# Cross-attention and expert block on one core: x of the first pair first, transposed context sums, last sums per batch, a new order

## The chip, the core and the metric

The kernel runs on one core of a Trainium2 chip. It has five engines that run their own instruction streams and wait for each other on semaphores: PE (TensorE, matmuls; its weight loads are shown apart as PEld), DVE (VectorE), ACT (ScalarE), POOL (GpSimd) and SP (SyncE, which issues DMAs). The metric is the time of one execution on the device in microseconds (us), as the median of several runs.

## The reference

Eight batches of 100 tokens with 256 features go through a transformer block with attention to themselves, attention to a context of 361 positions, and a feed-forward part; then through an expert layer in which each of 16 experts takes its 12 best tokens of each batch, beside a shared expert. All in float32. Cut to what matters:

```python
# attention block, x1 = layernorm(x)
z = self_attn(x1, Wq1, Wk1, Wv1)
x1 = layer_norm(x1 + z, ln1_g, ln1_b)
Q = x1 @ Wq2
K, V = context @ Wk2, context @ Wv2
energy = einsum('bqd,bkd->bqk', Q, K)          # then masked by length
z = einsum('bqk,bkd->bqd', softmax(energy / sqrt(DK)), V)
x1 = layer_norm(x1 + z, ln2_g, ln2_b)
z = relu(x1 @ fc1_w + fc1_b) @ fc2_w + fc2_b
x = x + layer_norm(x1 + z, ln3_g, ln3_b)
# expert layer, h = layernorm(x); scores = softmax(h @ gate_w.T)
topk_w, topk_idx = top_k(scores per batch and expert, 12)
x_tok = take(h, topk_idx)
eo = (gelu(x_tok @ Wg.T) * (x_tok @ Wu.T)) @ Wd.T * topk_w
out = zeros.at[topk_idx].add(eo)
shared = (gelu(h @ Ws_g.T) * (h @ Ws_u.T)) @ Ws_d.T
x = x + out + shared
```

## The kernel before

The batches are worked on in four pairs (unit j is pair j; where a step runs once per batch, unit b is the batch). Every step is a small function per engine, and four tables, `TENSOR_ORDER`, `SCALAR_ORDER`, `VECTOR_ORDER` and `POOL_ORDER`, say word for word in which order each engine runs its steps; `name.unit@bank` in the first also says which of eight PSUM banks the product takes. Before a product takes a bank, PE waits until the last reader of the bank's former holder is done (`LAST_READER`). Each function waits for its inputs on `done[...]`, and an engine that waits holds up everything behind it in its table.

The steps that the change and the prediction speak of:

- Start. SP loads the first two small weights (512 KB), x pair by pair, the constants (identity, masks, vectors) in one DMA between them, and then the rest. `st0`, `rs0` (GpSimd's rstd) and `nm0` normalise a pair; `xT` turns it on PE and ACT copies it (`xTc`); `m1` is the product of two weights (copied by `m1c`), `gT` uses both, `v` and `e1` follow. `const` clears a buffer on DVE and spreads constants into `bcol` and `bsel`. `keep` and the warm-up are products of zeros.
- Cross attention. `e2` is the energies of a batch, `cnt2`, `len2`, `mask2` and `exp2` the masked exponentials, `p2T` turns them (copy `p2Tc`). `u` (line 526) multiplies them with the context, tokens in the rows; `uc` (line 776) scales by 1/sum on ACT; `uT` turns u on PE (line 430, four transposes a pair) and ACT copies it (line 715); `z2` multiplies by a weight; `sum2` adds the residual on DVE (line 1016) and takes the statistics; `rs2`, `nm2` and `x2T` lead to the feed-forward products `f1` and `f2`, then `sum3`, `nm3`, `x3`, `st4`, `nm4` and `hT`. `x1a`, `x2a`, `x3m` and `xb` are GpSimd's multiplications and additions of row vectors.
- Shared expert: `shG` and `shU` (eight of each) need `hlo` of both pairs; `gel`, `hs`, `hsh` and `hsl` between them and `sd`. `lg` is the gate's product. `bc`, `sel`, `ga0` and `ga1` gather the chosen tokens.
- Routed experts: `G`, `U`, `hET` and `D` per expert on PE, `wh` casts and `wl` splits of the weights, `gelE`, `hE`, `hEh`, `hEl` and `eo` around them; SP moves each result into `eo_all` (`d_mv`).
- End: `scat` adds up per pair, first the experts 0 to 7 (units 0 to 3), then 8 to 15 (units 4 to 7); `fin` adds each to `xres` on DVE (line 1066), and SP stores a pair after its second `fin`.

Of the kernel before, what the change touches and what calls it, by code (L numbers as in the profile page):

```python
# [83 lines left out]
f2.1@0 uT.3@3 z2.3@7 x2T.2@4 keep.3@1 f1.2@2 hT.0@6 f2.2@5 x2T.3@3 keep.4@0 keep.5@1 f1.3@4 lg.0@7 keep.6@2 hT.1@6
f2.3@0 lg.1 shG.0@3 shU.0@1 shU.1@5 shG.1@4 shU.2@2 shG.2@6 shU.3@0 hT.2@3 shG.3@1 hT.3@4 lg.2 lg.3 keep.7@6 shG.4@5
shG.5@3 shU.4@4 scT.0@1 shU.5@6 shG.6@7 shU.6@2 bc.0@0 shU.7@1 bc.1@5 bc.2@3 shG.7@4 ga0.0@0 ga0.1@7 sd.0@5 ga1.0@6
ga0.2@2 ga1.1@4 bc.3@0 col.0@1 sd.1@3 ga1.2@7 ga0.3@6 slot.0@0 ga1.3@2 sd.2@4 sd.3@1 G.0@7 U.0@6 G.1@2 hET.0@0 U.1@5
D.0@7 G.2@6 U.2@0 hET.1@2 G.3@5 hET.2@7 D.1@6 U.3@0 G.4@2 D.2@6 U.4@5 hET.3@7 G.5@0 U.5@2 hET.4@6 D.3@7 G.6@5 U.6@0
# [6 lines left out]
m1c.0 xTc.0 xTc.1 gTc.0 xTc.2 gTc.1 exp1.0 p1Tc.0 vc.0 exp1.1 gTc.2 p1Tc.1 vc.1 xTc.3 m2c.0 x1Tc.0 gTc.3 g2Tc.0 x1Tc.1
vc.2 exp1.2 p1Tc.2 exp2.0 exp1.3 g2Tc.1 p1Tc.3 vc.3 exp2.1 shi.0 p2Tc.0 x1Tc.2 p2Tc.1 g2Tc.2 shi.1 exp2.2 uc.0 exp2.3
# [1227 lines left out]
```

## Time and profile before

| | us |
|---|---|
| median of 3 runs | 220.19 |
| lowest and highest | 219.58, 220.52 |
| the profiled execution | 219.51 |
| its span, first to last instruction | 217.7 |

The profile shows one execution. Times in it count from the span's start. Part 1 of its page is each engine's busy time, part 2 the same in 40 slices in tenths, part 4 the chain of work that ended last, part 5 groups of equal instructions and part 6 the DMAs. Matmuls overlap at their ends, which are modelled; in the chain of part 4 a row of n matmuls lasts from its start to what follows, so that its length by n is the step from one to the next.

### The profile page before, as it was taken

The page shows a single profiled execution, that of the slowest core. Times are in us where ns is not written, and L with a number is a line of the kernel's source. Part 1 is how long each engine was busy: PE and PEld are TensorE (multiplying, and loading weights), DVE is VectorE, ACT ScalarE, POOL GpSimd, SP SyncE. Part 2 cuts the span into 40 slices and gives each one's busy share as a digit, 9 for nine tenths or more (in the row PEclk, how much of TensorE's full clock was granted, in tenths as well). Part 3 has the DMA queues.
Part 4 walks back from the last instruction along what each step waited for, and adds up shares of the span by engine and source line. Part 5 has one row for each costly group of instructions (what it writes and reads, how often), then busy time and mean ns, then how long its engine had stood idle before and what let it go on. Part 6 is the DMA issues. An engine that isn't in the chain of part 4 may idle for free.

```text
span 217.7 us, 3705 instructions
## 1 busy us (share of the span) xinstructions
PE 207.3 (95%) x1239; PEld 169.5 (78%) x1239; DVE 163.4 (75%) x407; ACT 126.6 (58%) x237; POOL 95.5 (44%) x86
## 2 busy tenths in 40 slices
PE   7899999999999988999999999999999999999891
PEld 3598887767677856789999997787788777877770
DVE  0746779998886867689897978986968698855382
ACT  2135355655636333624977724988999799897200
POOL 0330471739646678546052000147254645586200
PEclk9999999999999999999999999999999999999999
DMA  5999999500004370000006305997989996822104
GB/s 155 302 416 413 407 421 418 239 2 0 2 3 154 137 281 8 3 0 0 2 3 236 152 0 187 356 307 262 331 300 309 351 308 232 260 73 59 36 18 151
DMA packets 10195, 39.70 MB, mean 182 GB/s; under 512 B 1152, under 2 KB 4288, under 8 KB 7872
## 3 DMA queue, kind: packets, MB, share of 16 engines
q1 hardware_dynamic: 10176, 39.46, 51.1%
q8 instruction: 10, 0.16, 0.4%
q14 instruction: 9, 0.07, 0.1%
HBM read 37.06 MB, written 0.82 MB: 174 GB/s over the span
## 4 chain that ended last, share of the span: by engine, by line
PE 75%; DVE 10%; ACT 4%; issue 4%; DMA 3%; POOL 2%; SPq 0%; ACTq 0%; DVEq 0%
PE psum L532 14%; PE psum L534 14%; PE psum L533 14%; PE psum L458 8%; PE psum L444 6%; PE psum L669 3%; DMA xres<-in_x 3%; PE psum L621 2%; PE psum L526 2%; PE psum L645 2%; PE psum L430 2%; DVE st L910 1%; PE psum L470 1%; DVE nz L937 1%; PE psum L502 1%
## 5 line engine op out<-in xcount | busy, mean ns | idle before, releaser
L1257 POOL TENSOR_TENSOR we_lo<-we,whi 128x1024 fp32r<-128x1024 f32 x16 | 41.6, 2608 | 59.4 <-ACT whi L848 59.4
L848 ACT CAST whi<-we 128x1024 fp32r<-128x1024 f32 x48 | 49.3, 1049 | 9.7 <-PE psum L534 9.7
L1165 DVE TENSOR_TENSOR we_lo<-we,whi 128x1024 fp32r<-128x1024 f32 x32 | 40.1, 1285 | 1.4 <-ACT whi L848 1.3
L532 PE MATMUL psum<-whi,xgh 128*96 128x512 f32 x64 | 25.8, 404 | 0.0
L534 PE MATMUL psum<-whi,xgl 128*96 128x512 f32 x64 | 25.2, 394 | 0.0
L533 PE MATMUL psum<-we_lo,xgh 128*96 128x512 f32 x64 | 25.2, 393 | 0.0
L1216 POOL TENSOR_SCALAR ve<-mv 100x2 f32<-100x2 f32 x20 | 7.6, 380 | 33.1 <-DVE mv L913 33.0
L444 PE MATMUL psum<-featA,wsm 128*128 128x200 f32 x96 | 18.4, 338 | 0.7 <-ACT featA L725 0.7
L532 PE MATMUL psum<-whi,hTh 128*96 128x256 f32 x64 | 18.2, 284 | 0.0
L534 PE MATMUL psum<-whi,hTl 128*96 128x256 f32 x64 | 18.0, 281 | 0.0
L533 PE MATMUL psum<-we_lo,hTh 128*96 128x256 f32 x64 | 17.9, 280 | 0.0
L444 PEld LDWEIGHTS psum<-featA,wsm 128*128 128x128 f32 x96 | 16.0, 190 | 2.3 <-ACT featA L725 2.1
L1178 DVE TENSOR_TENSOR x_all<-probs,psum 96x512 f32<-96x512 f32 x16 | 10.9, 678 | 6.3 <-ACT probs L858 5.4
L1183 DVE TENSOR_TENSOR hTl<-psum,hTh 128x384 fp32r<-128x384 f32 x16 | 8.9, 554 | 8.2 <-ACT hTh L870 8.0
L1217 POOL TENSOR_TENSOR rstd<-ve,nhalf 100x2 f32<-100x2 f32 x20 | 14.3, 715 | 1.7
L920 DVE TENSOR_SCALAR rn_all<-rn_all,mv,rstd 100x256 f32<-100x256 f32 x24 | 9.1, 423 | 6.6 <-POOL rstd L1217 6.6
L534 PEld LDWEIGHTS psum<-whi,xgl 128*96 128x96 f32 x64 | 10.3, 161 | 4.5
L533 PEld LDWEIGHTS psum<-we_lo,xgh 128*96 128x96 f32 x64 | 10.4, 162 | 3.1
L532 PEld LDWEIGHTS psum<-whi,xgh 128*96 128x96 f32 x64 | 10.3, 162 | 3.1
L725 ACT ACTIVATE featA<-psum,cst 128x200 f32<-128x200 f32 x16 | 7.4, 517 | 8.6 <-PE psum L430 8.6
L532 PE MATMUL psum<-hhi,we_lo 128*128 128x400 f32 x32 | 11.6, 361 | 0.5 <-DVE hlo L1040 0.5
L532 PEld LDWEIGHTS psum<-whi,hTh 128*96 128x96 f32 x64 | 10.3, 162 | 1.2 <-DVE hTl L1183 0.8
(153 smaller groups left out, 513.0 us busy)
## 6 DMA issues: line engine op xcount, KB each, us to landing
we<-in_w_moe SPq DMA_DIRECT2D x16, 1024.0 KB, 7.4
we<-in_w_moe SPq DMA_DIRECT2D x16, 512.0 KB, 5.5
region<-in_ctx_tok SPq DMA_DIRECT2D x2, 768.0 KB, 15.4
we<-in_ctx_tok SPq DMA_DIRECT2D x2, 768.0 KB, 21.3
...
```

The costliest lines, as they stand in the source:

```text
L444: last = mm(ps[:, 2 * m * T:2 * (m + 1) * T], w[:, k, m * P:(m + 1) * P], rhs[:, k, pair_cols(j)], start=(k == 0), stop=(k == KD - 1))
L458: last = mm(ps[0:T, i * D:(i + 1) * D], lhs[:, k, toks(2 * j + i)], w[:, k, :], start=(k == 0), stop=(k == KD - 1))
L532: mm(ps, a_hi, b_hi, start=first, stop=False)
L533: mm(ps, a_hi, b_lo, start=False, stop=False)
L534: return mm(ps, a_lo, b_hi, start=False, stop=last)
L848: nc.scalar.copy(whi[e % 2][:, cols], we[:, e % RING, cols]).then_inc(done["wh" + part], 1)
L920: last = v_.tensor_scalar(dst[:, b, :], src[:, b, :], mv[:, n, b, 0:1], rstd[:, n, b, :], ALU.subtract, ALU.mult)
L1165: v_.tensor_tensor(we_lo[:, e % RING, cols], we[:, e % RING, cols], whi[e % 2][:, cols].bitcast(F32), ALU.subtract).then_inc(done["wl" + p ...
L1178: v_.tensor_tensor(hE[:, e % 2, :], gel[0:SLOTS, e % 2, :], bank("U", e)[0:SLOTS, 0:F], ALU.mult).then_inc(done["hE"], 1)
L1183: v_.tensor_tensor(hTl[:, e % 2, :], bank("hET", e)[:, 0:KF * SLOTS], hTh[:, e % 2, :].bitcast(F32), ALU.subtract).then_inc(done["hEl"], 1)
L1217: g_.tensor_tensor(rstd[:, n, pair(j), :], ve[:, n, pair(j), :], nhalf[:], ALU.pow).then_inc(done[f"rs{n}"], 1)
L1257: g_.tensor_tensor(we_lo[:, e % RING, cols], we[:, e % RING, cols], whi[e % 2][:, cols].bitcast(F32), ALU.subtract).then_inc(done["wlD"], 1)
```

## The change

- SP loads x of the first pair ahead of everything. The constants go by ACT's queue in two DMAs, the identity (`d_ident`, for which the first transpose waits) and the rest (`d_cst`).
- `u`, `uc` and the transposes of `u` are gone. `uT` multiplies context by exponentials with the features in the rows at once; `sum2` scales by 1/sum on DVE, one instruction per batch.
- The last half's sums are taken per batch (`late` on PE, `last` on DVE) instead of per pair; the last pair is stored per batch, the last batch by ACT's queue.
- All four order tables and the banks are new.

```diff
-m1.0@0 keep.0@1 keep.1@2 keep.2@3 xT.0@4 xT.1@5 gT.0@6 gT.1@7 e1.0@1 xT.2@0 v.0@2 len1.0 e1.1@3 v.1@4 xT.3@5 len1.1
+keep.0@0 m1.0@1 xT.0@2 keep.1@3 keep.2@4 gT.0@5 xT.1@6 v.0@7 e1.0@0 gT.1@1 len1.0 xT.2@3 v.1@2 e1.1@4 p1T.0@5 gT.2@6
...
+            def load_x(j):
+                sp.dma_start(xres[:, pair(j), :], xv[:, pair(j), :]).then_inc(d_x[j], 16)
+
+            load_x(0)
             sp.dma_start(wsm[:, 0:2], w_small[:, 0:2]).then_inc(d_w1, 16)
-            for j in range(PAIRS):
-                sp.dma_start(xres[:, pair(j), :], xv[:, pair(j), :]).then_inc(d_x[j], 16)
-                if j == 1:
-                    sp.dma_start(cst[:], consts).then_inc(d_cst, 16)
+            for j in range(1, PAIRS):
+                load_x(j)
...
-            for j in range(PAIRS):
-                sp.wait_ge(done["fin"], PAIRS + j + 1)
+            for j in range(PAIRS - 1):
+                sp.wait_ge(done["last"], 2 * j + 2)
                 sp.dma_start(ov[:, pair(j), :], xres[:, pair(j), :]).then_inc(d_out, 16)
-            sp.wait_ge(d_out, 16 * PAIRS)
+            sp.wait_ge(done["last"], B - 1)
+            sp.dma_start(ov[:, B - 2:B - 1, :], xres[:, B - 2:B - 1, :]).then_inc(d_out, 16)
+            sp.wait_ge(d_out, 16 * (PAIRS + 1))
...
-                        eng.wait_ge(d_cst, 16)
+                        eng.wait_ge(d_ident, 16)
...
-            def u_(j):
+            def uT_(j):
 
                 eng.wait_ge(done["p2Tc"], 2 * j + 2)
-                ps = take_bank(eng, "u", j)
+                ps = take_bank(eng, "uT", j)
                 for i in range(2):
                     b = 2 * j + i
-                    for c in range(KS):
-                        last = mm(ps[0:T, i * D:(i + 1) * D], p2T[:, b % 4, c, :], context(j)[0][:, i, c, :],
-                                  start=(c == 0), stop=(c == KS - 1))
-                last.then_inc(done["u"], 1)
+                    for k in range(KD):
+                        c0 = (2 * k + i) * T
+                        for c in range(KS):
+                            last = mm(ps[:, c0:c0 + T], context(j)[0][:, i, c, k * P:(k + 1) * P], p2T[:, b % 4, c, :],
+                                      start=(c == 0), stop=(c == KS - 1))
+                last.then_inc(done["uT"], 1)
...
-            def scat(n):
-
-                hf, j = n // PAIRS, n % PAIRS
+            def scat(j):
+
                 for r in range(2):
-                    eng.wait_ge(d_mv[r], 16 * (hf + 1) * (HALF // 2))
+                    eng.wait_ge(d_mv[r], 16 * (HALF // 2))
...
+            def late(b):
+
+                if b == 0:
+                    eng.wait_ge(done["wsel"], 1)
+                    for r in range(2):
+                        eng.wait_ge(d_mv[r], 16 * HALF)
+                ps = take_bank(eng, "late", b)
+                mm(ps[0:T, 0:D], wsel[:, 1, b, :], eo_all[:, 1, b, :],
+                   start=True, stop=True).then_inc(done["late"], 1)
...
+            nc.scalar.dma_start(cst[:, C_IDENT:C_CAUSAL], consts[:, C_IDENT:C_CAUSAL]).then_inc(d_ident, 16)
+            nc.scalar.dma_start(cst[:, C_CAUSAL:], consts[:, C_CAUSAL:]).then_inc(d_cst, 16)
...
-            def uc(j):
-
-                eng.wait_ge(done["u"], j + 1)
-                eng.wait_ge(done["inv2"], j + 1)
-                for i in range(2):
-                    b = 2 * j + i
-                    last = act(u[:, b, :], bank("u", j)[0:T, i * D:(i + 1) * D], ACT.Copy,
-                               scale=rinv[:, 1, b:b + 1])
-                last.then_inc(done["uc"], 1)
...
+            eng.wait_ge(done["last"], B)
+            nc.scalar.dma_start(out.rearrange("b t d -> t b d")[:, B - 1:B, :],
+                                xres[:, B - 1:B, :]).then_inc(d_out, 16)
...
+            def sum2(j):
+                eng.wait_ge(done["inv2"], j + 1)
+                eng.wait_ge(done["z2"], j + 1)
+                eng.wait_ge(done["x1a"], j + 1)
+                for i in range(2):
+                    b = 2 * j + i
+                    last = v_.scalar_tensor_tensor(rn[:, 0, b, :], bank("z2", j)[0:T, i * D:(i + 1) * D],
+                                                   rinv[:, 1, b:b + 1], x1[:, b, :], ALU.mult, ALU.add)
+                then(last)
+                stats(2, j, rn[:, 0], "sum2")
...
+            def last(b):
+                eng.wait_ge(done["late"], b + 1)
+                eng.wait_ge(done["fin"], b // 2 + 1)
+                v_.tensor_tensor(xres[:, b, :], bank("late", b)[0:T, 0:D], xres[:, b, :],
+                                 ALU.add).then_inc(done["last"], 1)
```

What this makes of the order is shown at three places; a row is line, operation, output and inputs, the output's shape and a count of equal neighbours.

DVE at the start, before: statistics (`st0`, lines 910 and 913) and normalisation (`nm0`, line 920) of x.

```order
L1197 MEMSET cnt 128x8
L910 BN_STATS st<-xres 100x6 x2
L913 BN_AGGR mv<-st 100x2 x2
L910 BN_STATS st<-xres 100x6 x2
L913 BN_AGGR mv<-st 100x2 x2
L920 TENSOR_SCALAR xn<-xres,mv,rstd 100x256 x4
```

DVE at the start, now, with `const` as the rows of `cross`, `bcol` and `bsel`:

```order
L1220 MEMSET cnt 128x8
L996 MEMSET cross 100x4x23
L998 CAST bcol<-cst 128x8
L999 CAST bsel<-cst 128x800
L920 BN_STATS st<-xres 100x6 x2
L923 BN_AGGR mv<-st 100x2 x2
L930 TENSOR_SCALAR xn<-xres,mv,rstd 100x256 x2
L920 BN_STATS st<-xres 100x6 x2
L923 BN_AGGR mv<-st 100x2 x2
L930 TENSOR_SCALAR xn<-xres,mv,rstd 100x256 x2
```

`const` moved ahead of x, and the second pair's statistics behind the first pair's normalisation.

PE around the third and fourth pair's sums, before: `u` is line 526, the transposes of u and of the normalised tokens line 430, `z2` and `f2` line 458, `f1` line 444.

```order
L526 MATMUL psum<-we,p2T 100x256 x6
L458 MATMUL psum<-wsm,featB 100x256 x4
L430 MATMUL psum<-cst,rn_all 128x100 x8
L515 MATMUL psum<-cst,cross 128x100 x6
L458 MATMUL psum<-wsm,uT 100x256 x4
L444 MATMUL psum<-featA,wsm 128x200 x4
L526 MATMUL psum<-we,p2T 100x256 x6
L458 MATMUL psum<-wsm,featB 100x256 x4
L430 MATMUL psum<-cst,rn_all 128x100 x4
L458 MATMUL psum<-wsm,uT 100x256 x4
```

The same place now, `uT` being line 532:

```order
L532 MATMUL psum<-p2T,we 128x100 x12
L512 MATMUL psum<-cnt,ones 100x1
L462 MATMUL psum<-wsm,featB 100x256 x4
L519 MATMUL psum<-cst,cross 128x100 x3
L462 MATMUL psum<-wsm,uT 100x256 x4
L434 MATMUL psum<-cst,rn_all 128x100 x4
L519 MATMUL psum<-cst,cross 128x100 x3
L448 MATMUL psum<-featA,wsm 128x200 x4
L692 MATMUL psum<-warm 128x512 x2
L462 MATMUL psum<-wsm,featB 100x256 x4
L532 MATMUL psum<-p2T,we 128x100 x12
L434 MATMUL psum<-cst,rn_all 128x100 x4
```

Six products of 256 columns became twelve of 100; the fourth pair's sums moved from between `f1.1` and `f2.1` to behind `f2.1`, with a `keep` in their old place.

DVE at the end, before: the last `hEl` and `fin` with one `y` among them.

```order
L1178 TENSOR_TENSOR x_all<-probs,psum 96x512
L1183 TENSOR_TENSOR hTl<-psum,hTh 128x384
L1066 TENSOR_TENSOR xres<-psum,xres 100x512 x10
```

DVE at the end, now, with `last` as line 1102:

```order
L1206 TENSOR_TENSOR hTl<-psum,hTh 128x384
L1087 TENSOR_TENSOR xres<-psum,xres 100x512 x4
L1102 TENSOR_TENSOR xres<-psum,xres 100x256 x6
L1087 TENSOR_TENSOR xres<-psum,xres 100x512
L1102 TENSOR_TENSOR xres<-psum,xres 100x256 x2
```

The last four sums became eight of half the size, and one sum of the first half moved between the sixth and the seventh.

## Rows read from the trace of the kernel before

**Rows 1.** The page, parts 1 and 2: busy us (share) xinstructions; PE in slices.

```profile
PE 207.3 (95%) x1239; PEld 169.5 (78%) x1239; DVE 163.4 (75%) x407; ACT 126.6 (58%) x237; POOL 95.5 (44%) x86
PE   7899999999999988999999999999999999999891
```

**Rows 2.** Busy time by stretch: length, busy us (instructions) per engine, clock, DMA, GB/s.

```profile
0.00:8.00 8.00, 6.81 (x20) 3.60 (x21) 2.11 (x9) 1.45 (x2) 0.96 (x7) 1.00 0.73 198
...
80.00:100.00 20.00, 18.27 (x110) 15.55 (x109) 15.45 (x41) 7.46 (x15) 12.37 (x16) 1.00 0.08 32
...
160.00:180.00 20.00, 20.00 (x125) 16.05 (x124) 17.06 (x18) 17.82 (x26) 10.63 (x5) 1.00 0.95 323
```

**Rows 3.** The chain that ended last, short products on PE: start, length, line, count.

```profile
16.51 0.79 PE psum L470 x8
...
23.76 0.70 PE psum L470 x8
...
73.50 2.59 PE psum L526 x12
...
77.82 0.36 PE psum L430 x4
...
89.50 0.63 PE psum L574 x8
...
114.98 1.30 PE psum L621 x8
```

**Rows 4.** Groups of weight loads by line and shape: busy us, mean ns, idle before.

```profile
L444 PEld LDWEIGHTS psum<-featA,wsm 128*128 128x128 f32 x96 | 16.0, 190 | 2.3 <-ACT featA L725 2.1
...
L430 PEld LDWEIGHTS psum<-cst,xn 100*128 100x128 f32 x32 | 3.4, 140 | 1.9 <-DVE xn L920 1.5
L470 PEld LDWEIGHTS psum<-featA,featB 128*100 128x100 f32 x32 | 3.3, 168 | 0.2
```

**Rows 5.** Groups of DVE's instructions by line and shape, with the same columns.

```profile
L1165 DVE TENSOR_TENSOR we_lo<-we,whi 128x1024 fp32r<-128x1024 f32 x32 | 40.1, 1285 | 1.4 <-ACT whi L848 1.3
...
L1007 DVE SCALAR_TENSOR_TENSOR rn_all<-psum,rinv,xn 100x256 f32<-100x256 f32 x8 | 3.5, 476 | 1.4 <-PE psum L492 1.3
...
L1016 DVE TENSOR_TENSOR rn_all<-psum,x_all 100x512 f32<-100x512 f32 x4 | 2.7, 687 | 0.0
...
L989 DVE CAST bsel<-cst 128x800 bf16<-128x800 f32 x1 | 0.6, 566 | 0.0
```

**Rows 6.** The chain that ended last, 69 to 83 us: start, length, what.

```profile
69.72 0.41 ACT uT L715
70.18 1.97 PE psum L458 x8
...
81.10 0.94 ACT featA L725 x2
```

**Rows 7.** Timeline of the first 11 us; in brackets idle time and its releaser.

```profile
2.01 0.37 SPq L367 DMA_DIRECT2D cst<-in_consts  x1
...
6.04 0.75 DVE L910 BATCH_NORM_STATS2 st<-xres 100x6 f32<-100x256 f32 x2 [4.78 <-DMA xres<-in_x]
...
9.09 0.56 PE L430 MATMUL psum<-cst,xn 100*128 100x100 f32 x4
...
10.83 2.90 PE L444 MATMUL psum<-featA,wsm 128*128 128x200 f32 x16
```

**Rows 8.** The page, part 6: DMA issues, KB each, median us to landing.

```profile
xres<-in_x SPq DMA_DIRECT2D x4, 200.0 KB
...
wsm<-in_w_small SPq DMA_DIRECT2D x1, 512.0 KB, 4.3
cst<-in_consts SPq DMA_DIRECT2D x1, 362.0 KB, 6.1
```

**Rows 9.** Timeline of the end, 207 to 217.7 us.

```profile
207.96 5.34 PE L669 MATMUL psum<-rn_all,wsel 96*100 96x256 f32 x24
...
213.34 0.69 DVE L1066 TENSOR_TENSOR xres<-psum,xres 100x512 f32<-100x512 f32 x1 [0.17 <-PE psum L669]
```

More of the change, by code:

```diff
@@ L84 @@
[L84 to L88, printed above, removed]
@@ new lines @@
+len1.1 z1.0@7 xT.3@3 m2.0@0 p1T.1@1 v.2@2 z1.1@5 e1.2@4 x1T.0@7 gT.3@0 g2T.0@3 len1.2 e1.3@6 x1T.1@1 e2.0@7 e2.1@5
+len2.0 p1T.2@0 len1.3 g2T.1@3 z1.2@2 v.3@4 p1T.3@1 len2.1 p2T.0@0 e2.2@7 z1.3@6 p2T.1@3 x1T.2@2 e2.3@1 len2.2 g2T.2@4
+len2.3 uT.0@5 e2.4@0 p2T.2@3 x1T.3@2 z2.0@4 len2.4 e2.5@6 p2T.3@7 g2T.3@1 p2T.4@5 len2.5 uT.1@2 e2.6@3 z2.1@0 p2T.5@7
+len2.6 x2T.0@1 e2.7@5 f1.0@4 uT.2@2 len2.7 f2.0@6 p2T.6@1 z2.2@7 x2T.1@0 p2T.7@3 f1.1@4 keep.3@2 f2.1@5 uT.3@1 x2T.2@6
+z2.3@0 keep.4@3 f1.2@2 hT.0@7 keep.5@4 f2.2@5 x2T.3@1 lg.0@6 keep.6@3 f1.3@0 hT.1@4 f2.3@2 lg.1 shG.0@7 shU.0@1
@@ new lines @@
+shU.1@3 shG.1@5 shG.2@0 shU.2@4 shU.3@2 hT.2@7 shG.3@1 hT.3@5 lg.2 lg.3 keep.7@0 shU.4@3 shG.4@7 shG.5@5 scT.0@4
+shG.6@1 shU.5@0 shU.6@6 bc.0@2 bc.1@4 shG.7@7 bc.2@5 ga1.0@3 bc.3@1 ga0.0@2 ga1.1@4 ga0.1@0 ga0.2@5 sd.0@2 ga1.2@7
+ga1.3@3 shU.7@6 ga0.3@1 col.0@0 slot.0@5 sd.1@6 sd.2@4 sd.3@1 G.0@0 U.0@7 G.1@2 hET.0@5 U.1@3 D.0@0 G.2@7 hET.1@2
+U.2@5 G.3@3 D.1@0 hET.2@7 G.4@2 U.3@5 D.2@3 hET.3@0 U.4@7 G.5@5 D.3@2 hET.4@3 U.5@0 U.6@7 G.6@5 hET.5@0 D.4@3 G.7@2
+hET.6@5 U.7@7 D.5@0 U.8@2 hET.7@5 D.6@3 G.8@7 U.9@0 D.7@5 hET.8@6 G.9@7 G.10@3 U.10@2 D.8@7 hET.9@6 G.11@0 U.11@3
@@ L93 @@
+hET.10@5 G.12@2 hET.11@0 D.9@3 U.12@6 G.13@7 D.10@2 hET.12@5 D.11@3 U.13@6 G.14@0 hET.13@7 U.14@6 D.12@2 hET.14@5
+D.13@0 G.15@3 U.15@7 hET.15@6 D.14@2 D.15@4 scat.0@5 scat.1@0 keep.8@3 keep.9@7 scat.2@6 scat.3@2 late.0@4 late.1@5
+late.2@3 late.3@0 late.4@7 late.5@1 late.6@6 late.7@4
 """
 SCALAR_ORDER = """
[L95 to L96 removed]
@@ L118 @@
-hE.14 wlG.15 wlU.15 hEl.14 hE.15 hEl.15 y.2 fin.0 fin.1 y.3 fin.2 fin.3 fin.4 fin.5 fin.6 fin.7
+const.0 st0.0 nm0.0 st0.1 nm0.1 st0.2 nm0.2 cnt1.0 mask1.0 st0.3 cnt1.1 inv1.0 nm0.3 mask1.1 sum1.0 inv1.1 nm1.0
+sum1.1 cnt1.2 nm1.1 mask1.2 cnt2.0 cnt1.3 inv1.2 mask2.0 cnt2.1 mask1.3 sum1.2 mask2.1 nm1.2 inv2.0 cnt2.2 inv1.3
+cnt2.3 sum1.3 mask2.2 mask2.3 nm1.3 cnt2.4 mask2.4 slo.0 cnt2.5 sum2.0 slo.1 mask2.5 cnt2.6 inv2.1 nm2.0 sum2.1
+mask2.6 inv2.2 cnt2.7 slo.2 slo.3 nm2.1 mask2.7 sum3.0 nm3.0 sum2.2 x3.0 st4.0 nm2.2 sum3.1 inv2.3 nm4.0 nm3.1 sum2.3
@@ L119 @@
+hE.9 wlG.11 wlU.11 hE.10 wlG.12 hE.11 hEl.9 wlU.12 wlG.13 wlU.13 hEl.10 hE.12 hEl.11 wlU.14 wlG.14 hE.13 hEl.12 hEl.13
+hE.14 wlG.15 wlU.15 y.2 hEl.14 hE.15 hEl.15 fin.0 fin.1 y.3 fin.2 last.0 last.1 last.2 last.3 last.4 last.5 fin.3
+last.6 last.7
 """
 POOL_ORDER = """
-rs0.0 rs0.1 rs0.2 rs0.3 rs1.0 x1a.0 rs1.1 x1a.1 rs1.2 x1a.2 xb.0 rs1.3 x1a.3 xb.1 xb.2 xb.3 rs2.0 x2a.0 rs2.1 x2a.1
+rs0.0 rs0.1 rs0.2 rs0.3 rs1.0 x1a.0 rs1.1 x1a.1 rs1.2 x1a.2 rs1.3 x1a.3 xb.0 xb.1 xb.2 xb.3 rs2.0 x2a.0 rs2.1 x2a.1
@@ L695, in _ @@
                       shG=shared_up("shG", 0), shU=shared_up("shU", 1), sd=sd, lg=lg, scT=scT, bc=bc, col=col,
-                      ga0=gather("ga0", 0), ga1=gather("ga1", 1), G=expert_up("G", 0), U=expert_up("U", 1), hET=hET, D=down, slot=slot, scat=scat, keep=keep)
+                      ga0=gather("ga0", 0), ga1=gather("ga1", 1), G=expert_up("G", 0), U=expert_up("U", 1), hET=hET, D=down, slot=slot, scat=scat, late=late, keep=keep)
             for name, unit in tensor_order:
```

82 lines of the change are left out of this document (33 added, 49 removed), and 2 rows, old and new, of the table LAST_READER.

## The prediction, made before the change was timed

> **What bounds the kernel now.** I read the page's busy shares first, then its 40 slices, then busy time by stretch, then the chain of waits, and last the timelines of the first 12 us, of the two products that are rewritten, and of the end. PE is busy for 95% of the span and at 9 in all but six slices [rows 1]. From 160 to 180 us it has no idle time at all; from 80 to 100 us it is busy 18.27 of 20 us, while DVE has 4.5 us free and ACT over 12 [rows 2]. So PE's own work sets the time almost everywhere. The places where it does not are the first 11 us (x arrives, is normalised, transposed), the waits of the last pairs in the attention part, where ACT stands on the chain between two products [rows 6], and the last 4.4 us after PE's last product [rows 9]. An edit is worth what it takes from PE, or from those places; what it does to ACT, DVE or GpSimd elsewhere counts only if one of them becomes late.
>
> **The context sums (on PE, the large term).** Before, a pair costs `u` and then the transpose `uT`: 12 matmuls of 256 columns in 2.59 us and four transposes in 0.36, as the chain shows them, without overlap [rows 3]. Four pairs: 11.8 us. After, `uT` is made at once: 12 products a pair, each of 100 columns over a weight tile of 128 columns, in the two passes that a float32 product shows here (6 products were 12 matmuls), so 24 matmuls a pair and 96 in all. What does one step cost? No row has 128 weight columns of float32 under so short a stream. With 100 weight columns and 100 streamed, 8 take 0.70 to 0.79 us, a step of 0.088 to 0.099 [rows 3]. The telling row is the gate's product (line 574): only 16 columns stream, and still 8 take 0.63, a step of 0.079 us [rows 3]. So it is the weight load that sets the pace of short products, not the stream. A float32 load of 100 columns is on record with 168 ns, one of 128 with 190 [rows 4]: 22 ns more. I add them to 0.089, the middle of 0.079 and 0.099, and take 0.111 us. 96 x 0.111 = 10.6, so PE is relieved of 1.2 us. The ends: the transposes, which also load 128 columns, step by 0.36/4 = 0.090 (8.6 us, -3.2), but their load is on record with 140 ns only [rows 4], so they may be a cheaper kind; and 128-column loads under 192 streamed columns step by 1.30/8 = 0.163 (15.6 us, +3.8) [rows 3]. I stay near the middle because the load rows differ by 22 ns, not by 74.
>
> A rule speaks for the cheap end. The Trainium skill, "TensorE: Matmul & The Clock Gate", section "Step-by-step: what each phase is for", says that the next weights are loaded while the current matmul streams, so that a load hides. If it hid here, the stream of 100 columns would set the step, as at the cheap end above. The gate's row does not bear that out for streams this short, so I give that case a chance below and do not take it.
>
> **What leaves ACT and enters DVE.** ACT loses `uc` and DVE takes the scaling into `sum2`: two instructions of 476 ns instead of one of 687 [rows 5], 4 x 0.265 = +1.06 us in all. DVE has 4.5 us free in the busiest of these stretches [rows 2], so only the last pair's 0.27 can stand on the path to the shared experts. One hop (wait, `uc`, wait) less between the sums and `z2` shortens a pair's latency.
>
> **The waits of PE there.** The `uT` copy of pair 2 stood on ACT behind two exponentials, and the third `z2` started 0.46 us after that copy began [rows 6]; its copy now stands ahead of them: about -0.3. `f1.2` waited behind the affine copy of 0.94 us; now `z2.3`, 8 matmuls like that third `z2` (1.97 us), stands between `x2T.2` and `f1.2` and covers it: -0.9. `f2.2` waited in the same way for the copy of `f1.2`; `keep.5` now covers about half of that. Against these: `u.3` used to fill the same two kinds of wait of pair 1, and now only `p2T.7` and `keep.3` stand there, which opens about 0.9 and 0.5. With DVE's 0.27 the balance is -0.4; I allow -1.5 to +1.5, because normalising the last pairs goes DVE, GpSimd, DVE, GpSimd, and all four of GpSimd's `xb` now stand between `x1a.3` and `rs2.0`.
>
> **The start.** x of pair 0 is issued first, but DVE now begins with `const.0`, which waits for the constants. So `st0.0` starts when both are there and the 0.57 us broadcast [rows 5] plus 0.1 is done. Before, x was used at 6.04 us and the first transpose ran at 9.09: 3.05 us later [rows 7]. The first 512 KB took 4.3 us to land; the constants, issued at 2.01, took 6.1, behind 912 KB [rows 7, 8]; that is 8.1 us. In the new order 200 KB of x and 362 KB of constants come first on two queues, nearly what that first load carried, so about 5.1 to 5.4 us; `st0.0` then starts at 5.9, hardly before. `gT.0` no longer stands behind `xT.1`: it needs the first transpose (8.95), its copy and `m1c`, so about 10.2 instead of 10.83. But DVE now waits out GpSimd's rstd before it begins pair 1, so the second transpose comes 3.05 us after the first, where before it was through by 10.83, and the keeps and `v.0` have to fill that. Net -0.2; from -1.0 (constants at 4.5, if the two queues do not hinder each other) to +1.8 (constants at 7.2: the 8.1 us of before, less one pair of x that no longer goes ahead of them).
>
> The Trainium skill, "DMA: Bandwidth & Descriptors", section "Issuing engines are not separate DMA queues", says that loads issued by several engines share the same DMA engines and save the issue time only. By it ACT's queue brings the constants no sooner than their share of the bytes allows. The trace has loads from SP alone and cannot show it.
>
> **The experts.** The routed experts keep their products, in nearly the same order, on a PE without idle time [rows 2]. In the shared part `shU.7` moves behind `sd.0` and most gathers. `sd.2` needs `hs.7`, `hsh.7` and `hsl.7`, and `wlG.0` now stands between them on DVE; the cover is `ga0.3`, `col`, `slot` and `sd.1` on PE. I cost it at nothing; if that cover is too short, `sd.2` waits by about that one weight split, 1.3 us [rows 5].
>
> **The end.** The last eight sums take as many PE steps as the four they replace (16 matmuls), so PE still ends near 213.3 [rows 9]. On DVE `fin.3`, 0.69 us [rows 9], now stands between `last.5` and `last.6`: two sums of 256 columns after it (I take 0.42 each, from 0.687 for 512 and 0.476 for a dearer one of 256) end at 214.4, where `fin.7` ended at 214.03. From there the span still ran 3.7 us for 200 KB [rows 9]; the last store is now half that, and at the 198 GB/s of the first 8 us [rows 2] 100 KB are 0.5 us less. Net -0.1, from -0.6 to +0.4.
>
> **Sum.** -1.2 - 0.4 - 0.2 - 0.1 = -1.9 us. The profiled execution took 219.51 us (span 217.7), so 217.6; the median, 220.19, lies 0.68 higher, which gives 218.3 us.
>
> **Rivals.** (1) *Loads hide*: the step is 0.090, 96 of them 8.6 us, and the sum is -3.2 - 0.4 - 0.2 - 0.1 = -3.9: 216.3 us. For it: the transposes. Against: the gate's step. (2) *The constants gate DVE*: they land at 7.2, the first transpose is later than before, +1.8 in place of -0.2: 220.3 us. For it: they landed 6.1 us after issue before. x first is then of no use, and the change does not do what it says. (3) *The vector chain eats the gain*: the late `rs2.0` and the longer `sum2` make `x2T` wait, +1.5 in place of -0.4: 220.2 us. For it: every normalisation on DVE waits for GpSimd's rstd. Against: DVE's free time [rows 2]. (4) *Loads do not overlap at 128 columns*: the step is 0.163, PE gets 3.8 us more work, 220.19 + 3.8 - 0.7 = 223.3 us: slower. It decides above (11.8 + 0.7)/96 = 0.130 us a step. For it: 190 ns a load. Against: 100-column loads of 168 ns step by 0.079. (5) *The waits close* (-1.5 and a start of -1.0): 216.4 us.
>
> **How the numbers follow.** Forecast 0.42, (1) 0.16, (2) 0.14, (3) 0.10, (4) 0.05, (5) 0.13. A measurement of this kernel tells about 0.5% from no change, 1.1 us: faster is below 219.1, slower above 221.3. The forecast's own bounds reach past 219.1 in some 2 of 10. Faster: 0.34 + 0.16 + 0.13 + 0.02 = 0.65; slower: 0.05 and a few parts of (2) and (3), 0.09; same 0.26. The range leaves out (4) and the far ends of (1) and (5): 215.9 to 220.6.
>
> **What would show it.** In the new profile the `uT` matmuls in a row: 24 in about 2.7 us is right, 2.2 is rival (1), 3.9 is rival (4). The first `st` row of DVE near 5.9 us with a wait on the constants ahead of it; after 7 it is (2). The first shared product near 92 us, where it was at 93.8. PE's digits staying at 9 from there. The last sum of DVE 0.3 us later within its stretch, and the span's end 3.2 us after it. The prediction is wrong if PE shows new waits of more than 1 us in the expert part.

## The result, and the profile after

The changed kernel takes 218.93 us (median of 20 runs, 217.65 to 220.71), the kernel before 219.52 (20 runs, 218.77 to 220.67): the two medians are 0.6 us apart. The ratio on record for these runs is 0.9948, 95% interval 0.9925 to 0.997, some 1.1 us faster. The forecast was 1.9 us. The profiled execution took 218.38 us with a span of 216.6, where it was 219.51 and 217.7. The small gain hides two large steps of opposite sign: between the two profiles the start lost 2.0 us and the attention part won 2.9.

The page of the changed kernel, parts 1, 2 and 4, answers to [rows 1]:

```profile
span 216.6 us, 3761 instructions
...
PE 206.1 (95%) x1271; PEld 170.2 (79%) x1271; DVE 167.8 (77%) x415; ACT 123.7 (57%) x229; POOL 95.6 (44%) x86
...
PE   7599999999999799999999999999999999999892
...
PE 87%; DVE 3%; DMA 3%; issue 2%; ACT 2%; POOL 0%; DVEq 0%; ACTq 0%; POOLq 0%
```

Part 4 of the page before, for comparison:

```profile
PE 75%; DVE 10%; ACT 4%; issue 4%; DMA 3%; POOL 2%; SPq 0%; ACTq 0%; DVEq 0%
```

PE's second slice fell from 8 to 5, and the two 8s in slices 15 and 16 became 9s, with a new 7 in slice 14. On the chain PE has 87% where it had 75, and DVE 3% where it had 10: the waits for DVE in the attention part are nearly gone.

The timeline of the first 13 us answers to [rows 7] (start, length, engine, line; in brackets idle time and its releaser):

```profile
7.27 0.17 DVE L998 CAST bcol<-cst 128x8 bf16<-128x8 f32 x1 [5.79 <-DMA cst<-in_consts]
...
7.84 0.75 DVE L920 BATCH_NORM_STATS2 st<-xres 100x6 f32<-100x256 f32 x2
...
10.88 0.56 PE L434 MATMUL psum<-cst,xn 100*128 100x100 f32 x4 [1.82 <-DVE xn L930]
...
12.14 1.06 PE L448 MATMUL psum<-featA,wsm 128*128 128x200 f32 x5
```

DVE stands until 7.27 for the constants; statistics start at 7.84 (before 6.04), the first transpose at 10.88 (9.09), `gT.0` at 12.14 (10.83).

The chain that ended last, the context sums (L532) and the last pairs, answers to [rows 3] and [rows 6]:

```profile
45.97 2.76 PE psum L532 x24
...
64.54 2.65 PE psum L532 x24
...
71.81 0.52 ACT featA L742
72.36 1.64 PE psum L448 x8
74.03 0.75 ACT featB L742 x2
74.82 1.97 PE psum L462 x8
76.79 2.67 PE psum L532 x24
79.48 0.50 ACT uT L732
80.03 1.97 PE psum L462 x8
82.00 0.43 PE psum L692 x2
82.43 1.37 PE psum L448 x8
```

24 products in 2.65 to 2.76 us, a step of 0.110 to 0.115. ACT stands on the chain ahead of `f1.1` and `f2.1` (72.36, 74.82), where it did not before, and no longer ahead of `f1.2` (82.43): `z2.3` and a `keep` now cover its copy.

Groups by line and shape, for [rows 4] and [rows 5]: the new load of 128 columns, and the new `sum2`.

```profile
L532 PEld LDWEIGHTS psum<-p2T,we 128*128 128x128 f32 x48 | 5.7, 192 | 0.1
...
L1028 DVE SCALAR_TENSOR_TENSOR rn_all<-psum,rinv,x_all 100x256 f32<-100x256 f32 x8 | 3.5, 476 | 0.5 <-issue 0.5
```

Busy time by stretch (length, then busy us of PE, PEld, DVE, ...), first before, then after:

```profile
44.00:60.00 16.00, 15.26 (x82) 11.35 (x83) 13.78 (x44) 9.44 (x24) 10.70 (x12) 1.00 0.00 1
```

```profile
44.00:60.00 16.00, 16.00 (x107) 13.36 (x106) 13.64 (x43) 7.95 (x21) 12.07 (x12) 1.00 0.01 2
...
160.00:180.00 20.00, 20.00 (x122) 16.00 (x121) 16.35 (x18) 18.57 (x27) 11.22 (x5) 1.00 0.98 321
```

The waits from 44 to 60 us are gone, and the expert part is as full as in [rows 2]. The end, for [rows 9]:

```profile
208.81 3.62 PE L685 MATMUL psum<-rn_all,wsel 96*100 96x256 f32 x16
...
211.95 0.68 DVE L1087 TENSOR_TENSOR xres<-psum,xres 100x512 f32<-100x512 f32 x1
212.73 0.76 DVE L1102 TENSOR_TENSOR xres<-psum,xres 100x256 f32<-100x256 f32 x2
213.18 0.30 SPq L404 DMA_DIRECT2D out<-xres  x1
213.52 0.57 ACTq L902 DMA_DIRECT2D out<-xres  x1
```

Two points on PE cut each trace at the same places: the transpose `x1T.0`, by which the same products (but for zeros) are done in both orders, and the first shared product, `shG.0`. From PE's timelines (us), of all kernels but e11, which leaves out parts of the sums, and e6, which stands at its place below:

| kernel | first transpose | x1T.0 | shG.0 | between | span | ratio (interval) |
|---|---|---|---|---|---|---|
| before | 9.09 | 26.90 | 93.78 | 66.88 | 217.7 | 1 |
| after | 10.88 | 28.85 | 92.86 | 64.01 | 216.6 | 0.9948 (0.9925-0.997) |
| e1_const_later | 8.90 | 26.75 | 90.78 | 64.03 | 214.4 | 0.9805 (0.9763-0.9847) |
| e2_sums_alone | 9.98 | 27.78 | 94.59 | 66.81 | 218.6 | 1.0032 (0.9998-1.0066) |
| e3_before_const_first | 12.04 | 31.21 | 98.10 | 66.89 | 221.8 | 1.0196 (1.015-1.0242) |
| e4_one_queue | 10.80 | 30.20 | 94.23 | 64.03 | 217.8 | 0.9968 (0.9929-1.0007) |
| e5_keeps_ahead | 10.96 | 30.40 | 94.42 | 64.02 | 217.9 | 0.9957 (0.9923-0.9991) |
| e7_before_slo | 9.98 | 27.54 | 94.61 | 67.07 | 218.5 | 1.0011 (0.9977-1.0045) |
| e8_old_end | 8.65 | 26.50 | 90.53 | 64.03 | 214.6 | 0.9812 (0.9777-0.9847) |
| e9_keeps_added | 10.45 | 28.41 | 92.43 | 64.02 | 216.0 | 0.9922 (0.9887-0.9957) |
| e10_both | 9.00 | 26.85 | 90.88 | 64.03 | 215.1 | 0.9876 (0.9832-0.9919) |
| e12_before_counts | 9.39 | 26.88 | 92.66 | 65.78 | 216.5 | 0.996 (0.9927-0.9994) |

### The profile page after: what moved, and what is told of

Its sections match the earlier page's. It is cut to its first block, busy times and chain, and to the rows that moved or that the text cites. A ratio compares the mean times of both kernels' runs of the same rounds, so it can differ in the third digit from the quotient of the medians.

```text
span 216.6 us, 3761 instructions
## 1 busy us (share of the span) xinstructions
PE 206.1 (95%) x1271; PEld 170.2 (79%) x1271; DVE 167.8 (77%) x415; ACT 123.7 (57%) x229; POOL 95.6 (44%) x86
## 4 chain that ended last, share of the span: by engine, by line
PE 87%; DVE 3%; DMA 3%; issue 2%; ACT 2%; POOL 0%; DVEq 0%; ACTq 0%; POOLq 0%
PE psum L538 14%; PE psum L540 14%; PE psum L539 14%; PE psum L462 10%; PE psum L448 7%; PE psum L532 5%; PE psum L506 5%; DMA cst<-in_consts 3%; PE psum L434 2%; PE psum L627 2%; PE psum L651 2%; PE psum L496 2%; PE psum L674 2%; PE psum L474 1%; PE psum L685 1%
## 5 line engine op out<-in xcount | busy, mean ns | idle before, releaser
L1188 DVE TENSOR_TENSOR we_lo<-we,whi 128x1024 fp32r<-128x1024 f32 x32 | 42.8, 1370 | 0.7 <-ACT whi L855 0.5
L1239 POOL TENSOR_SCALAR ve<-mv 100x2 f32<-100x2 f32 x20 | 6.6, 330 | 33.5 <-DVE mv L923 33.5
L1240 POOL TENSOR_TENSOR rstd<-ve,nhalf 100x2 f32<-100x2 f32 x20 | 14.9, 744 | 1.7
L539 PE MATMUL psum<-hlo,we_lo 128*128 128x400 f32 x32 | 11.1, 345 | 0.0
```

The costliest lines, as they stand in the source:

```text
L539: mm(ps, a_hi, b_lo, start=False, stop=False)
L1188: v_.tensor_tensor(we_lo[:, e % RING, cols], we[:, e % RING, cols], whi[e % 2][:, cols].bitcast(F32), ALU.subtract).then_inc(done["wl" + p ...
L1240: g_.tensor_tensor(rstd[:, n, pair(j), :], ve[:, n, pair(j), :], nhalf[:], ALU.pow).then_inc(done[f"rs{n}"], 1)
```

## The experiments

Two theories were open after the result. In the first, the late start and the closed waits are two separate terms. In the second, the waits closed only because PE came late, so that the start costs nothing.

**The start, with the order of `const` alone** (on the changed kernel, and the mirror of it on the kernel before):

```diff
-const.0 st0.0 nm0.0 st0.1 nm0.1 st0.2 nm0.2 cnt1.0 mask1.0 st0.3 cnt1.1 inv1.0 nm0.3 mask1.1 sum1.0 inv1.1 nm1.0
+st0.0 nm0.0 st0.1 nm0.1 st0.2 nm0.2 cnt1.0 mask1.0 st0.3 cnt1.1 inv1.0 nm0.3 mask1.1 sum1.0 inv1.1 nm1.0 const.0
```

> The changed kernel with one edit: const on DVE goes back to its old place, behind the second nm1 statistics instead of ahead of x. In the changed kernel the first transpose ran at 10.88 us (before: 9.09) because DVE waited until 7.27 for the constants. Theory 1 (the late start is a loss of its own): DVE begins as soon as x of the first pair is there, near 5 us; gT.0 then waits only for m1 (its weights landed at about 7.0, m1 runs 1.99 and its copy 0.58), so it starts near 9.9 instead of 12.14, and the end comes about 2 us sooner: a ratio to the kernel before near 0.986. Theory 2 (the late start is absorbed: PE's waits of the attention part closed only because PE came late): gT.0 is 2 us earlier too, but PE's idle time between 30 and 94 us grows by 1.5 us or more and the end comes at most 0.5 us sooner: a ratio of 0.992 or more.

Measured: 215.83 us (215.30 to 216.25), ratio 0.9805. The timeline shows x used at 4.14:

```profile
4.14 0.75 DVE L920 BATCH_NORM_STATS2 st<-xres 100x6 f32<-100x256 f32 x2 [2.88 <-DMA xres<-in_x]
...
7.07 1.99 PE L419 MATMUL psum<-wsm 128*128 128x256 f32 x8 [1.76 <-DMA wsm<-in_w_small]
...
8.90 0.51 PE L434 MATMUL psum<-cst,xn 100*128 100x100 f32 x4
...
10.23 1.59 PE L448 MATMUL psum<-featA,wsm 128*128 128x200 f32 x8
```

From there everything is 2.1 us earlier than in the changed kernel; the part between `x1T.0` and `shG.0` is 64.03 us against 64.01. The second theory falls: no wait opened. The median fell by more than the trace, 3.1 us; the part on the clock below shows why.

> The kernel before with one edit: const on DVE goes ahead of x's statistics, so DVE waits for the constants, which landed at about 8.1 us there. The first statistics start near 8.8 instead of 6.04 and the first transpose near 11.8 instead of 9.09. Theory 1 (a late start is a loss of its own): the end comes 2.0 to 2.8 us later, a ratio of 1.009 to 1.013. Theory 2 (absorbed by waits of PE between 30 and 94 us, of which this kernel has about 5.5 us): at most 0.8 us, a ratio below 1.004.

Measured: 223.98 us, ratio 1.0196, more than either theory said. The first transpose is 2.95 us late, as expected, but `x1T.0` is 4.31 late, and that stays to the end. The other 1.36 us are PE's clock: the sixteen `gT` products took 4.58 us instead of 2.90, and a wait between the first two transposes that was 0.32 shorter gave a part back.

```profile
14.00:17.00 3.00, 3.00 (x11) 3.00 (x10) 1.65 (x6) 0.65 (x2) 1.07 (x3) 0.50 1.01 413
```

The granted clock (third number from the end) is 0.50 there, the lower of its two levels (1.2 instead of 2.4 GHz), after PE had stood 2.73 us ahead of the first transpose.

**The loads.** Constants issued by SP behind x and the first weights, instead of by ACT:

```diff
-            nc.scalar.dma_start(cst[:, C_IDENT:C_CAUSAL], consts[:, C_IDENT:C_CAUSAL]).then_inc(d_ident, 16)
-            nc.scalar.dma_start(cst[:, C_CAUSAL:], consts[:, C_CAUSAL:]).then_inc(d_cst, 16)
...
             sp.dma_start(wsm[:, 0:2], w_small[:, 0:2]).then_inc(d_w1, 16)
+            sp.dma_start(cst[:, C_IDENT:C_CAUSAL], consts[:, C_IDENT:C_CAUSAL]).then_inc(d_ident, 16)
+            sp.dma_start(cst[:, C_CAUSAL:], consts[:, C_CAUSAL:]).then_inc(d_cst, 16)
```

> The changed kernel with the constants' two loads issued by SP, behind x of the first pair and the first weights and ahead of the other pairs, instead of by ACT; const still ahead of x on DVE. Theory 1 (the queues share the same DMA engines, and the bytes ahead decide): 200 + 512 + 362 KB are under way either way, the constants land near 7.2 to 7.5 as in the changed kernel, the first weights sooner (near 6), and the time is the same within 0.4 us, a ratio of 0.993 to 0.997. Rival (a second queue hinders the first): both land at 6.5 or earlier, the first transpose near 10.1, and the end 0.7 us sooner, near 0.991. Other rival (ACT's queue gives the constants a share of their own that SP's queue does not): they land after 8 and the time is 0.8 us longer, near 0.998.

Measured: 219.67 us, ratio 0.9968, not to be told from the changed kernel's. DMA issues (KB each, us to landing), of the changed kernel and of this one:

```profile
wsm<-in_w_small SPq DMA_DIRECT2D x1, 512.0 KB, 5.8
cst<-in_consts ACTq DMA_DIRECT2D x1, 298.0 KB, 6.1
```

```profile
wsm<-in_w_small SPq DMA_DIRECT2D x1, 512.0 KB, 4.0
cst<-in_consts SPq DMA_DIRECT2D x1, 298.0 KB, 5.1
```

DVE's wait for the constants ended at 7.27 with ACT's queue and at 7.18 without: the second queue brought them no sooner, and cost the first weights 1.8 us. So the bytes under way decide, as expected. What was not expected is the longer idle time of PE: with the weights early, `m1` was done and PE stood 3.56 us ahead of the first transpose, and again the clock fell:

```profile
8.00:11.00 3.00, 0.20 (x2) 0.21 (x3) 1.74 (x8) 0.00 (x0) 0.93 (x2) 1.00 1.05 320
11.00:14.00 3.00, 3.00 (x12) 2.08 (x11) 1.82 (x8) 0.49 (x1) 0.93 (x2) 0.53 0.99 412
```

The first transpose came 0.08 us sooner than in the changed kernel, `x1T.0` 1.35 us later.

The change's loads alone on the kernel before (x first, constants by ACT as in the diff above, `const` and all orders as before):

> The kernel before with the change's loads alone: x of the first pair first, the constants by ACT's queue in two DMAs; const on DVE and all other orders as before. Theory 1 (these loads bring nearly nothing by themselves, since the first weights now land near 7.0 instead of 5.1 and m1 holds PE): the first statistics come about 1.5 us sooner, but PE starts m1 at 7.07 instead of 5.43 and the first gT product stands between 10.6 and 11.2, as before at 10.83; ratio 0.998 to 1.002. Rival (x first is worth its sooner landing): gT.0 near 9.5 and a ratio near 0.994.

Measured: 221.61 us (219.91 to 223.52), ratio 1.0065 (1.0034 to 1.0095). Both theories missed: these loads alone make the old order slower. The profiled execution, 223.52 us, is the longest of the twelve and cannot stand for the median, but it shows where such an execution loses:

```profile
7.43 3.78 PE L417 MATMUL psum<-wsm 128*128 128x256 f32 x8 [1.80 <-DMA wsm<-in_w_small]
11.01 2.77 PE L679 MATMUL psum<-warm 128*128 128x512 bf16 x6
```

`m1` started at 7.43 instead of 5.43, as the first weights landed later. Then it and the six zeros took 3.78 and 2.77 us instead of 2.37 and 1.46, though the column of the granted clock reads 1.00 there. `x1T.0` came at 30.91, 4.0 us late, and the part up to `shG.0` is 66.90 us, as before: all of the loss lies at the start. How the 1.4 us of the ratio divide between late weights and slow products stays open.

**The clock.** Zeros moved, then zeros added, ahead of the first transpose of the changed kernel:

```diff
-keep.0@0 m1.0@1 xT.0@2 keep.1@3 keep.2@4 gT.0@5
+keep.0@0 m1.0@1 keep.1@3 keep.2@4 xT.0@2 gT.0@5
```

> The changed kernel with two products of zeros (keep.1, keep.2) moved from behind the first transpose to ahead of it, into PE's idle time there. Nothing else. Theory (the clock drops in some executions): the profiled execution of the changed kernel kept a granted clock of 1.00 through its 2 us wait ahead of the first transpose, while with the constants on one queue the same wait was 3.8 us and the clock then 0.50 for some 3 us. If executions of the changed kernel differ in this, shortening the wait by 0.86 us takes away the long ones: gT.0 stays near 12.1, the span near 216.6, and the median comes down from 0.995 towards 0.990 of the kernel before, with a smaller spread. Rival (the spread has another source): the first gate product waits for the copy without cover either way, same span within 0.3 us and the same ratio, 0.994 to 0.996.

Measured: 219.25 us (217.64 to 220.51), ratio 0.9957, no narrower: the expectation failed. Its windows show why:

```profile
11.00:14.00 3.00, 2.33 (x10) 2.16 (x11) 1.82 (x8) 0.49 (x1) 0.93 (x2) 0.75 0.98 408
14.00:17.00 3.00, 3.00 (x14) 2.52 (x14) 1.37 (x6) 0.98 (x2) 0.93 (x2) 0.68 1.00 410
```

The wait ahead of the transpose shrank to 0.99 us, but behind it, where the zeros had stood, PE now waited 0.67 for the copy, and the clock fell.

```diff
-keep.0@0 m1.0@1 xT.0@2 keep.1@3 keep.2@4 gT.0@5
+keep.0@0 m1.0@1 keep.10@3 keep.11@4 keep.12@6 keep.13@7 xT.0@2 keep.1@3 keep.2@4 gT.0@5
```

> The changed kernel with four more products of zeros (0.43 us each, 1.7 us together) in the 2.0 us in which PE waits ahead of the first transpose; those behind it stay. They fit into the wait, so a start at full clock is not delayed. Theory (in a part of the executions of the changed kernel this wait lets the clock fall to half for some 3 us, as the traces of the kernels with constants on one queue and with the zeros moved ahead show it): the span stays near 216.6, the first gate product near 12.1, the executions lie within 1 us of each other and the median comes down to about 217.7, a ratio near 0.991. Rival (the spread of 3 us comes from the loads or from elsewhere): the same spread, ratio 0.994 to 0.996.

Measured: 217.79 us, ratio 0.9922. Six of nine executions lie between 217.60 and 217.85 and three from 218.69 to 219.47; of the changed kernel's 20, ten lie above 219. So most of its upper executions are gone by nothing but work in an idle time.

Only one execution of a kernel has a profile, but the mean granted clock of every execution is on record, and it shows what the upper ones are. Of the changed kernel's 20, the ten below 219 us have 0.995 to 1.000 and the ten above have 0.980 to 0.991; their medians are 217.9 and 219.5. So the 3.1 us between the medians of e1 and the changed kernel are 2.1, as in the traces, against the ten at the higher clock. Nine of twelve executions of e4 have 0.992 or less, all six of e3, eight of twelve with the zeros moved (e5, so moving them took nothing away), one of nine with the zeros added (219.47 us), and none of the twelve of e1 and e8. The other two upper ones of e9 (218.69 and 218.74) have 0.995, so something else made them longer. The kernel before falls too, in 17 of its 72 executions beside these experiments.

**The context sums alone**, on the kernel before: `uT` as in the change at `u`'s places, without `uc` and with the new `sum2`.

> The kernel before with the transposed context sums alone (u, uc and the transposes of u out; uT at u's old places; the scaling in sum2); start, end and all other orders as before. PE's work falls from four times (2.55 to 2.59 + 0.35) to four times 2.70, that is by 0.9 us. Theory 1 (the new order closed the waits of the attention part): those waits stay, first transpose at 9.1, and the time falls by 0.9 us or a little less, a ratio near 0.996. Rival A (the hop over uc was what PE waited for): also the waits ahead of z2 and of what follows it close, 1.5 us more, a ratio near 0.989. Rival B (sum2's scaling on DVE makes x2T late): no gain, 0.999 to 1.002.

Measured: 220.33 us, ratio 1.0032. Rival B (no gain) comes nearest, though 1.0032 lies above its 1.002, and its mechanism, a late `x2T`, is only a part of it: PE's work fell by 1.1 us, and the part between `x1T.0` and `shG.0` is 66.81 us, as before (66.88). In the old order the saved time came back as waits: ahead of `z2.0`'s neighbour `len2.4` 0.54 instead of 0.18, ahead of `x2T.0` 0.79 instead of 0.33, both for DVE, and a new 0.68 ahead of `x2T.3`. (The 0.9 us by which the span is longer are a later start of this execution, 9.98 against 9.09.)

**The waits from 44 to 60 us.** First the splits of the shared weights moved back on DVE:

```diff
-slo.0 inv2.0 cnt2.3 mask2.2 slo.1 mask2.3 nm1.3 inv2.1 cnt2.4 cnt2.5 mask2.4 mask2.5 sum2.0 slo.2 nm2.0 cnt2.6 inv2.2
-mask2.6 cnt2.7 sum2.1 slo.3 nm2.1
+inv2.0 cnt2.3 mask2.2 mask2.3 nm1.3 inv2.1 cnt2.4 cnt2.5 mask2.4 mask2.5 sum2.0 slo.0 nm2.0 slo.1 cnt2.6 inv2.2
+mask2.6 cnt2.7 sum2.1 slo.2 slo.3 nm2.1
```

> The kernel before with four instructions of DVE moved: the splits of the shared weights (slo.0 to slo.3, 0.6 to 0.7 us each), which stand among the masks of the second and third pair, go behind sum2.0 and sum2.1, where DVE waits for GpSimd's rstd, much as the new order has them. Theory 1 (these splits, on DVE's chain between 42 and 60 us, cause the waits of PE that the new order closed there): the waits of PE ahead of the first context sums (0.49), ahead of z2.0 (0.34) and ahead of x2T.0 (0.55) go, and PE is 0.9 to 1.4 us earlier at 65 us; the end comes 0.7 to 1.4 us sooner, a ratio of 0.994 to 0.997. Rival (the waits come from the masks' own chain, or the splits return as a wait elsewhere): PE is at most 0.4 us earlier, a ratio of 0.998 or more.

Measured: 219.98 us, ratio 1.0011; 67.07 us between the two points, and the three waits as they were (0.33, 0.18, 0.33 in the timeline). The theory falls, though the splits stand on the chain there. Then three moves taken from the new order:

```diff
-... nm1.2 inv1.3 sum1.3 cnt2.2 slo.0 ... nm1.3 inv2.1 cnt2.4 cnt2.5
+... nm1.2 cnt2.2 inv1.3 sum1.3 slo.0 ... nm1.3 cnt2.4 inv2.1 cnt2.5
-x2T.0@0 e2.7@5 p2T.5@4 len2.6 z2.1@1
+e2.7@5 p2T.5@4 len2.6 x2T.0@0 z2.1@1
```

> The kernel before with three moves out of the new order: on DVE the counts cnt2.2 go ahead of inv1.3 and sum1.3, and cnt2.4 ahead of inv2.1; on PE the transposes x2T.0 go behind e2.7, p2T.5 and len2.6. Theory (PE's waits between 44 and 60 us were waits for counts that stood behind other work on DVE, and for normalised tokens called too early; moving the shared weights' splits took nothing of them): the waits ahead of len2.2 (0.49), len2.4 (0.34) and x2T.0 (0.55) close, PE is 1.2 us or more earlier at 65 us against the first transpose, ratio 0.993 to 0.996. Rival (each is bound by DVE's chain as a whole, and the waits come back a step later): at most 0.5 us of the 1.38 go, ratio 0.998 or more.

Measured: 218.43 us, ratio 0.996. PE's timelines, before and with the moves:

```profile
44.23 0.21 PE L508 MATMUL psum<-cnt,ones 128*100 128x1 f16 x1 [0.33 <-DVE nz L937]
...
50.78 0.21 PE L508 MATMUL psum<-cnt,ones 128*100 128x1 f16 x1 [0.18 <-DVE nz L937]
...
59.30 0.56 PE L430 MATMUL psum<-cst,rn_all 100*128 100x100 f32 x4 [0.33 <-DVE rn_all L920]
```

```profile
43.72 0.17 PE L508 MATMUL psum<-cnt,ones 128*100 128x1 f16 x1
...
48.08 0.56 PE L430 MATMUL psum<-cst,rn_all 100*128 100x100 f32 x4 [0.21 <-ACT rn_all L776]
```

The three waits are closed, one of 0.21 opened (for `uc`, which the change removes), and the part is 65.78 us: 1.1 of the 2.9 us are these three moves.

**The step of short products**, on the kernel of e1, each pair in its own shape:

```diff
+                            if j == 0:
+                                last = mm(ps[:, c0:c0 + T], w, e, **edge)
+                            elif j == 1:
+                                last = mm(ps[0:T, c0:c0 + T], w[:, 0:T], e, **edge)
+                            elif j == 2:
+                                last = mm(ps[:, c0:c0 + T // 2], w, e[:, 0:T // 2], **edge)
+                            else:
+                                last = mm(ps[0:64, c0:c0 + T], w[:, 0:64], e, **edge)
```

> The changed kernel with const at its old place, and the transposed context sums of the four pairs in four shapes: pair 0 as it is (weights of 128 columns, 100 streamed); pair 1 with weights of 100 columns; pair 2 with 50 streamed columns; pair 3 with weights of 64 columns. Pairs 1 to 3 leave parts of the sums out, so its time is not to be compared; the step of the 24 products in a row of each pair is read, 0.111 to 0.114 us for pair 0. Theory (the weight load sets the pace): pair 1 steps by 0.088 to 0.099, pair 2 by 0.111 as pair 0, pair 3 by 0.06 to 0.08. Rival 1 (the streamed columns set it): pairs 1 and 3 stay at 0.111, pair 2 falls to 0.06. Rival 2 (a fixed time per product): all at 0.111.

Measured, by its chain:

```profile
43.33 2.76 PE psum L535 x24
52.90 2.20 PE psum L537 x24
61.66 2.61 PE psum L539 x24
73.87 2.22 PE psum L541 x24
```

Steps of 0.115, 0.092, 0.109 and 0.093 us. Half the stream changes little, fewer weight columns a lot: at 128 columns the load sets the pace. With 64 columns it goes no lower than with 100, so something else holds the step at 0.092 there; what it is was not tried. The theory holds for three of four shapes.

**The end, and a try to beat e1.** The old end (sums and stores per pair, all by SP) on the kernel of e1:

> The changed kernel with const at its old place (as in the run of 0.9805) and with the old end: the last half's sums per pair, stores per pair, all by SP. It measures the end alone. Theory (the end is worth 0.1 to 0.3 us): PE's last product ends at the same time within 0.1 us of that run, the span runs 4.3 to 4.5 us after it instead of 4.2, ratio 0.981 to 0.983. Rival (the store of half the size and the second queue shorten the last store): 0.5 us or more is lost, a ratio of 0.984 or more. Other rival (the fifth sum between the last two and a second queue cost as much as they save): no difference or a gain.

Measured: 215.77 us, ratio 0.9812. From PE's last product to the span's end 4.55 us (214.6 less 210.05), with the new end 4.09: 0.46 us in the trace, between theory and rival, and too little for the medians to show. Then `fin.3` sooner and one zero less:

```diff
-keep.0@0 m1.0@1 xT.0@2 keep.1@3 keep.2@4 gT.0@5
+keep.0@0 m1.0@1 xT.0@2 keep.1@3 gT.0@5
-fin.2 last.0 last.1 last.2 last.3 last.4 last.5 fin.3 last.6 last.7
+fin.2 fin.3 last.0 last.1 last.2 last.3 last.4 last.5 last.6 last.7
```

> The changed kernel with const at its old place, and two further edits: fin.3 on DVE ahead of the first of the last eight sums instead of between the sixth and the seventh, and one product of zeros less between the first transpose and the first gT product. From the trace with const at its old place: the last sum on DVE ended about 1.2 us after PE's last product, of which 0.4 is fin.3 out of place, and gT.0 stood 0.4 us behind m1's copy because of that product. Theory: 0.4 us at the end and 0.2 to 0.4 at the start, span 213.6 to 213.9, ratio 0.977 to 0.978. Rival (the last store and not the last sum sets the end, and the first gT product waits for something else): 0.980 to 0.981.

Measured: 216.94 us (215.85 to 218.65), ratio 0.9876 (0.9832 to 0.9919): no gain on e1, and by the medians a loss, though the two intervals still touch. `gT.0` came no sooner (10.32 against 10.23). DVE's last sum came 0.6 us sooner after PE's last product, but the last wait of SP, for the stores, grew (e1, then this kernel):

```profile
SPq L151 <- DMA out<-xres: 2.7, 1, 2.7
```

```profile
SPq L151 <- DMA out<-xres: 3.6, 1, 3.6
```

In these two profiles the last stores took longer when they came closer together, so `fin.3` in its odd place cost nothing. The executions spread over 2.8 us again, where e1's spread over 1: one of the six ran at the lower clock (218.65 us, 0.991), which fits the zero taken away, and what spreads the other five over 1.5 us stays open. The best kernels here are e1, the change with `const` left where it was, and e8, not to be told apart.

## Why the forecast came near, and which steps failed

By the two points, the end of PE's last product (213.30 and 212.43) and the span, the 1.1 us between the two profiles are: start +1.95, context sums -1.06, waits -1.81, the rest of PE's work +0.05, the end -0.23.

- **Context sums, -1.2: held.** The step taken was 0.111, measured 0.110 to 0.115; -1.06 in all (before 10.47 for `u` and 1.36 for the transposes, after 10.77). The reason, the weight load, is borne out by e11. In the changed kernel 48 such loads keep PEld busy for 5.7 us, 0.119 each, with 0.1 idle: the 192 ns of one overlap its neighbours. Rival 1, by which loads hide, is not borne out: a step near 0.090 came only with 100 weight columns or fewer. The Trainium skill's "TensorE: Matmul & The Clock Gate", "Step-by-step: what each phase is for", has the next weights loaded while the current product streams; the trace agrees only in part, as halving the streamed columns moved the step from 0.115 to 0.109. But e2 shows that the term is worth nothing in the old order: the prediction took it as a gain of its own. That it is worth its 1.06 us in the new order is read from the products' lengths; no run has the new order with the old sums.
- **Start, -0.2: failed.** The step at fault is "200 KB of x and 362 KB of constants come first on two queues, nearly what that first load carried, so about 5.1 to 5.4 us". The 512 KB of the first weights were left out; they share the engines, and the constants were there at 7.2. Rival 2 had the place, the time (7.2) and the price (+1.8, measured +1.95). The Trainium skill's "DMA: Bandwidth & Descriptors", "Issuing engines are not separate DMA queues", has DMAs of different issuing engines run on the same DMA engines; e4 agrees, with the constants at 7.27 from ACT's queue and at 7.18 from SP's. That the change's first aim was lost by its own order of `const` is shown by e1 (2.1 us back). The +1.95 itself is from single executions: with the same start the first transpose came between 9.09 and 9.98 (before, e2, e7, e12).
- **Waits, -0.4 within -1.5 to +1.5: the sign held, the size lies outside the bounds.** The single items of the last pairs came about as written: the waits ahead of `f1.2` (0.58 us idle in PE's timeline before), `f2.2` (0.49) and `z2.2` closed, and waits of 0.76 and 0.40 opened ahead of `f1.1` and `f2.1`. The step that failed is the first paragraph's, which named as places only "the waits of the last pairs"; the chain between 32 and 59 us, mostly on DVE, was not costed. e12 gets 1.1 us there from three moves; the other 0.7 is nearer the forecast; which edits bring it was not tried.
- **Experts, 0: held.** From `shG.0` to the first routed product 38.15 us against 38.06, and `sd.2` did not wait.
- **End, -0.1: held**, -0.23 in the traces; its price by itself is 0.46 (e8).

So the sum came near by luck: a start 2.15 us too good and waits 1.4 us too small cancelled for the most part. The time came near by luck too. The 0.68 us that the prediction added for the median came from three runs, and with 20 the median before, 219.52, is the profiled execution's 219.51. Without it the forecast is 217.6. On the other side, half of the changed kernel's executions ran at the lower clock, some 1.6 us longer, for which the prediction has no term; those at the higher clock have a median of 217.9.
